# Local attention of a four-block transformer: adding the score masks by 64x64 quadrant products, with all engine orders and the bank list replaced

## The chip, the cores and the metric

One core of a Trainium2 chip runs the whole program. The metric is the device time of one execution in microseconds; three runs of the kernel before gave 722.02, 722.13 and 722.89 us, and their median, 722.13 us, is the time before.

## The reference, cut to what matters

The program computes, on x of shape (4, 512, 128), two stages with a residual each:

- xn = layernorm(x); x = x + causal_attention(xn) + local_transformer(xn). The causal attention has one head of width 64. The local transformer has 2 layers on batches of 1024 tokens in the reference's text, and runs here on 4 batches of 512 tokens; each layer has 8 heads of width 64.
- xn = layernorm(x); x = x + multi_query_attention(xn) (8 query heads of width 128, one key and one value head, no mask) + gated MLP(xn).

The change touches the local attention alone. A token of window i (64 tokens) looks at window i-1 and window i:

```
bk, bv = (look_around(bk), look_around(bv))        # keys of the window before and of this one: 128 keys
sim = einsum('bhwid,bhwjd->bhwij', bq, bk)
mask = (i < j) | (i > j + WINDOW) | (j == -1)
sim = where(mask, -finfo.max, sim)
attn = softmax(sim, axis=-1)
```

The kernel adds -1e30 to the masked scores instead of replacing them. The scores are sums in PSUM, TensorE's accumulators, so the mask is one more product into the same place: identity times mask matrix.

## The kernel before, in words

The kernel is one program of five engine streams. Each stream is a list of work items, taken from a text in which each letter is one item: `ORDER["PE"]` has 884 items for TensorE, and there are texts for ScalarE (ACT), VectorE (DVE), GpSimd (POOL) and the DMA queue of SyncE (SP). Lower-case letters are the local transformer ("w" kinds), upper-case letters the causal attention and the last stage ("a" kinds). No engine leaves its own order; what stands between the engines is semaphore waits. PSUM has 7 banks of 128 x 512 f32 for all products but one (`y_ps`), and the text `BANKS` has one digit for each of the 834 products that fill a bank. A product first waits until the item that used its bank before has been read by its last reader (class `Ring`, and the head of TensorE's loop). When it is done it raises `bank_filled` by 1, and its readers wait for a count, which is its place in TensorE's order plus one.

The local transformer has 2 layers x 4 batches x 2 groups of four heads = 16 units u. A unit makes, for each of its four token tiles of 128 tokens: query and key products (`wQK`, letter q), rotation and norm (DVE, then POOL: L564, L571 to L582, L590), four transposes (`wQT`, t, L1250), and the copies of these by ACT into QT and KT (L783, L784). Then come the scores.

One unit has four score items `wS` (letter s), so there are 64; two that belong together, T even and T odd, are a pair (32 pairs). A pair is half a sequence (t = 0 or 1), two token tiles of four heads: the even item is the bank of the heads in the upper 64 rows of QT, the odd item that of the lower 64 rows. A bank holds four blocks of 128 query rows x 128 keys. In the code before, each item of a pair issues a mask product of its own, over all 128 rows and 512 columns (L1261; at t = 0 as two halves of 256 columns, L1258 and L1259, since the first block of a sequence has another mask). The even item issues nothing else. The odd item, after its mask, waits for the copy of the last transposes (`wQT`, 2t+1) and issues 16 score products for both banks (L1272). They are 64x64 quadrants of the array: rows by the head h, columns by the window w, in the order (0,0), (1,1), (0,1), (1,0), each 64 rows deep, 64 query rows wide and 128 keys long. Each of these f32 products is two instructions in the trace, so a pair has 32.

After the scores, DVE takes the maxima of a bank (L1017), ACT the exponentials and their sums (L712, four of each), DVE the reciprocal (L1025), POOL scales (L596), TensorE transposes (`wTR`, r, L1281), ACT copies (L793), and TensorE multiplies with the values (`wAV`, v, L1298). All readers of a pair's banks wait for the odd item.

Between its even and its odd item the order before has other work: the odd item stands between 1 and 48 places behind the even one (28, 4, 19, 12, 1, ... in TensorE's order), 10.6 in the mean. The last `wS` is item 496 of 884 (counted from 0), the last output product of a unit (`wWO`) item 545. The second layer norm of the first batch (`aX1`, X, with L1098) is item 387; until then, the only upper-case work is the first causal attention and its inputs, and after it the last stage's heads are there to be put between.

Of the kernel before, what the change touches and what calls it, by code (L numbers as in the profile page):

```python
# [13 lines left out]
P = 128  # L14
B, N = 4, 512
NI = N // P
DQ = 64
DEPTH, HEADS, DH = 2, 8, 64
WIN = 64
# [7 lines left out]
MASKED = -1.0e30  # L27
# [16 lines left out]
NQB = 4  # L44
# [13 lines left out]
def f32(ap):  # L58
# [36 lines left out]
        "NVQKqsqSqSqSSppppNRKQRSSNtqKQtRqtsqtRqsNrOsRZRVSstqrtSqrtSRqvtrqSQRsKsvOpRVZtSqrtsqRtrqStqRssrpswrvS"  # L95
        "vppwtrqsrtsqRtvqtsqOrRVZrslsvsptpqtbqrtqrtsqgrggrssSwdvdvrtsqrdptpqtrqtsqfsRrwsvlvspptqwrbtqrtSqtqvr"
        "srgsgvgspdpdtqrdtsqrwtvqftrqsrRslvspspwtqrStbqrtsqvrtqrgsgsgvrsdtdqrdtpqtsqfrtsqpRrswsvlvrOtpqrtbqtr"
        "qtrqspgsgsgZwsvdvdtrqdrtpqptrqtsqrswsfvlvrsptpqwbtrqtqsvtsqrsrgsgrgvdddpwtrqtlqvtsfqrtsXqrsvrbpsppNw"
        "VQKQtrqgSgSgvrSrSQRtSRqRSROtRqSPStQRqOvRSRSsPOsRdtdPdRSrsOStRQfPtrRGtUrsSOSDpPrRpRsSswOvlRPvrSrQsbSG"
        "SUROrSRPSRQGOURDSPRrSODXgPgRgRSwNvdSdQdSvSOSKwfRPRSRQRSORSOPRSPRlROSGQRUPSbRSGSUSXQRSRSORVRSRPSGQRFS"  # L100
        "RSRSOSRQRSPRDSRSUSDQONRSRPRSORSRSPQRSDRgRgdgdSdSOSRQSKfPRSRSRSOQRSPRSRSRSOQRSPRSRSRSOQRSPRSRSRSOQRVP"
        "RSRFRSGSUSOQRSPRDRSRSOSRQPRSRSGRUSODRSPQRSRSXSORSRQPRSRNSRSGSUQOGRDPRSRSRSUSOQRKPRORSRSPSGSRQSRSRSRS"
        "UQOGRVPRSRFRSOSRSPQRDSRSRSUSDQODRSPRSRSRSOQRSPRSRSRSOQRSPRSRSRSORSRPRSORSRSPRORRPOPF"),
    "ACT": (
        "WWNhVWQKMWqWWEqEWEWpWqWpNqRWEhKWQRENtqKpQptREqtqtRehqNerOReRVEtqetrqERtErqvtrqQREKevOpRetVqrtEqRtreq"
        "tReqreEprevvpphtrqErtqRteqvteqOrRereVevtppqtbtqrerqtereqrgggevvrtEqretpqtrptqeqeRrhevvpptqertqrtbtqE"
        "vrqrevgggetpqretpqretvqtrqhrRevepeptqretqrtbqevrtqreEgggvrteqrtetqpqetrqpreRehvvreOtpqrtbqtrtrqpqeeg"
        "ggvevrtqertpqtprtqerqeJevhvretpqJpbtqtrqvtJeqrererJvgggetJqrtpqvtqrterqevrbpppNeVeQKQtqrgggEvErEQERr"
        "RERqREtOtRqEtERQqOvRREEeORetRrEeOREQttrRGterEOEprRpReEeOvRvrrQEbeEREOGreERQERGORRErEORgggEvRNEQvEOKE"
        "RERREQREOREORREROGEQRbEREGEQERREOERVRRYEGEQRREREEOREQRERREEQONERERREORREEQRERRgggEEORQEKERREREOQERRE"  # L110
        "REREOQERREREREOQERREREREOQERVYRRERGEEOQERRERREEORQERREGEREORQERREEOERREQRRNEREGEQOGERRREREEOQERKRORR"
        "EEGERQEREREREQOGERYVRREREOREQERREREEQOERERREREOQERREREREOQERREREREOERREREORREREORROY"),
    "DVE": (
        "TCNWWLhQKVWSqSTSqSINqITRLqIKIhQRNSTSILqKQRIqssqRiNhqiLsZRsSiRVIqSiSqRIIqvSqRsKsQiIvRZiSVqsIsqSRiqRsi"
        "qiswISivvwhqsIsqRiqvsiqsRZimisVsikvqqissqiiqSsswddvivIqdiqsqsfqiRwsihmvisvkqwiSqqvsqisIvssddiqdiqwiv"
        "qfqsRmsvishiskiwqiSqssqviqisIsdvdidqisqsfqiqsiswRimvhvkiqqqssqisiZswdvdivdqiqsqsiwqsifsmvihvkiqwqssv"
        "qJiqsisivdddiwJqmvqkfsqXisTqNvissLwiViQKQqSSSIvSIIQISRRISRqORISRSIqIRQqvSORSIsRIsiOdRdSdIisRsSiORIQf"
        "RGUSiISOIRRsSswiIiOvmRvkSQsIsSSiIRIOGSUSIRQIiRGOUSRRSIIOXTRNSwdSvdLSdSvQISIRIOwKfIRSRIRSQRIOISRIORSR"
# [8 lines left out]
        "TdddIIIIIIIImIIUbIIUIIITIIIIIIIIUIIIIIIIIdddIIIIIIIIIIIIIIIIIIIIUIIIIIIIIIUIIIITIIIIUIIIUIIIIIIIIIUI"  # L127
        "IIIIIIUIIIIIIIIIIIIIIIIIII"),
    "SP": (
        "pppppppJpHppppJpJJJpppFFFF"),  # L130
}


# [121 lines left out]
def build(nc, io):  # L255
    plan = Plan()
    ring = Ring(plan)
# [56 lines left out]
    with ExitStack() as ctx:  # L314
# [6 lines left out]
        bank = ctx.enter_context(nc.psum_tensor("bank", [P, RB, 512], F32))  # L321
# [1105 lines left out]
```

## Time and profile before

| | us |
|---|---|
| median of 3 runs | 722.13 |
| the profiled execution | 723.11 |
| its span, first to last instruction | 721.1 |
| TensorE (PE) busy | 676.5 (94%) |
| TensorE weight loads (PEld) busy | 547.5 (76%) |
| VectorE (DVE) busy | 581.3 (81%) |
| ScalarE (ACT) busy | 533.3 (74%) |
| GpSimd (POOL) busy | 499.5 (69%) |

The execution's time is 2.0 us longer than its span, which is what lies around the first and the last instruction. "Busy" of TensorE includes the modelled run-out of each product: a product of 512 columns is shown as 0.39 to 0.40 us long while products of that kind start 0.23 to 0.24 us apart. So the distance between starts, not the shown length, is what a product costs TensorE, and short waits don't show as idle time.

### The profile page before, as it was taken

To read this page: it belongs to the slowest core of one execution; us is meant where nothing else is said; L and a number is where in the kernel's file an instruction comes from. 1 tells how busy PE (TensorE), PEld (TensorE's weight loads), DVE (VectorE), ACT (ScalarE), POOL (GpSimd) and SP (SyncE) were. 2 spreads that over 40 slices of the span, in tenths; PEclk is the share of its full clock that TensorE was granted. 3 is DMA by queue.
4 is the path that set the end of the run, shared out by engine and by line. 5 is a ranking of instruction groups with operands and counts; after the bars stand their busy time and mean duration, and the time that the engine had idled before them with its cause. 6 is when DMAs were issued, how large, how long until landed. Compare 5 with 4: busy or idle time off the path is not lost.

```text
span 721.1 us, 15524 instructions
## 1 busy us (share of the span) xinstructions
PE 676.5 (94%) x5458; PEld 547.5 (76%) x5458; DVE 581.3 (81%) x1297; ACT 533.3 (74%) x1482; POOL 499.5 (69%) x618
## 2 busy tenths in 40 slices
PE   5677999999898999989999999999999999999996
PEld 3456878687676777757788887888888888888884
DVE  5987889788787888879797788899687878878763
ACT  5656897988988889896987676676766667667662
POOL 4997888999989989998868374464454454543451
PEclk9788999999999999999999999999999999999999
DMA  7300010000100000210100000000000000000000
GB/s 216 111 24 1 3 44 2 25 23 24 34 24 1 25 23 24 70 42 3 44 1 2 23 1 1 1 1 16 1 0 1 16 1 1 0 1 16 1 0 15
DMA packets 14988, 15.59 MB, mean 22 GB/s; under 512 B 1728, under 2 KB 12736, under 8 KB 14912
## 3 DMA queue, kind: packets, MB, share of 16 engines
q1 hardware_dynamic: 14912, 14.61, 7.2%
q8 instruction: 44, 0.72, 0.4%
q14 instruction: 32, 0.26, 0.1%
HBM read 7.26 MB, written 1.05 MB: 12 GB/s over the span
## 4 chain that ended last, share of the span: by engine, by line
PE 64%; DVE 6%; ACT 4%; POOL 4%; issue 2%; DVEq 0%; ACTq 0%; POOLq 0%
PE bank L219 15%; PE bank L220 14%; PE bank L221 14%; PE bank L1152 8%; PE bank L1298 3%; PE bank L1272 2%; PE bank L1281 2%; PE y_ps L219 1%; PE bank L1250 1%; PE y_ps L221 1%; PE y_ps L220 1%; ACT weights L712 1%; DVE rot_b L1010 1%; POOL weights L596 1%; DVE sumsq L992 1%
## 5 line engine op out<-in xcount | busy, mean ns | idle before, releaser
L602 POOL TENSOR_TENSOR weights<-weights,inv 128x512 f32<-128x512 f32 (+3 forms) x144 | 143.7, 1006 | 116.1 <-DVE inv L934 115.8
L705 ACT ACTIVATE weights<-bank,negmax 128x512 f32<-128x512 f32 (+3 forms) x144 | 98.4, 683 | 27.0 <-DVE negmax L927 8.1
L927 DVE TENSOR_REDUCE negmax<-bank 128x1 f32<-128x512 f32 (+3 forms) x144 | 94.9, 660 | 15.9 <-PE bank L221 12.5
L944 DVE TENSOR_TENSOR WL<-bank,WH 128x512 fp32r<-128x512 f32 (+3 forms) x144 | 94.0, 656 | 11.8 <-ACT WH L737 7.4
L712 ACT ACTIVATE weights<-bank,wnegmax 128x128 f32<-128x128 f32 x256 | 91.9, 389 | 12.8 <-DVE wnegmax L1017 3.1
L737 ACT CAST WH<-bank 128x512 fp32r<-128x512 f32 (+3 forms) x144 | 82.0, 577 | 23.5 <-PE bank L1152 23.3
L564 POOL TENSOR_TENSOR rot<-rot,rot_b 128x512 f32<-128x512 f32 x64 | 82.8, 1293 | 12.8 <-DVE rot_b L1010 12.6
L1152 PE MATMUL bank<-ident,weights 128*128 128x128 f32 x552 | 84.2, 273 | 1.5 <-DVE rot_b L1010 1.1
L1152 PEld LDWEIGHTS bank<-ident,weights 128*128 128x128 f32 x552 | 67.7, 140 | 18.4 <-DVE rot_b L1010 1.4
L596 POOL TENSOR_TENSOR weights<-weights,winv 128x512 f32<-128x512 f32 x64 | 67.4, 1055 | 6.6 <-DVE winv L1025 6.6
L620 POOL TENSOR_TENSOR HL<-gl,HH 128x512 fp32r<-128x512 f32 (+1 forms) x36 | 46.8, 1300 | 33.4 <-DVE gl L979 33.2
L590 POOL TENSOR_TENSOR rot<-rot,norm_inv 128x512 f32<-128x512 f32 x64 | 68.1, 1065 | 0.0
L219 PE MATMUL bank<-WH,VH 128*128 128x512 f32 (+1 forms) x176 | 62.8, 357 | 0.3 <-DVE WL L944 0.3
L220 PE MATMUL bank<-WL,VH 128*128 128x512 f32 (+1 forms) x176 | 62.0, 353 | 0.0
L221 PE MATMUL bank<-WH,VL 128*128 128x512 f32 (+1 forms) x176 | 62.0, 352 | 0.0
L219 PE MATMUL bank<-KH,QH 128*128 128x512 f32 x128 | 58.5, 457 | 0.1
L712 ACT ACTIVATION_READ_ACCUMULATOR weights<-bank,wnegmax 128x1 f32 x256 | 58.1, 227 | 0.0
L219 PE MATMUL bank<-w_h,hh 128*128 128x256 f32 (+1 forms) x128 | 52.1, 407 | 4.5 <-ACT weights L705 1.8
L992 DVE TENSOR_REDUCE sumsq<-sq 128x8 f32<-128x512 f32 x64 | 43.3, 677 | 13.7 <-ACT sq L765 9.6
L748 ACT CAST OH<-bank 128x512 fp32r<-128x512 f32 x26 | 15.3, 587 | 48.6 <-PE bank L221 48.6
L221 PE MATMUL bank<-KH,QL 128*128 128x512 f32 x128 | 50.6, 395 | 0.0
L220 PE MATMUL bank<-KL,QH 128*128 128x512 f32 x128 | 50.5, 395 | 0.0
(187 smaller groups left out, 1975.6 us busy)
## 6 DMA issues: line engine op xcount, KB each, us to landing
V<-V SPq DMA_DIRECT2D x32, 192.0 KB, 2.9
V<-l_w_all_in SPq DMA_DIRECT2D x6, 259.5 KB, 3.1
gl<-l_w_all_in SPq DMA_DIRECT2D x6, 259.5 KB, 3.1
x_tok<-l_x_in SPq DMA_DIRECT2D x4, 256.0 KB, 5.9
out_dram<-x_tok SPq DMA_DIRECT2D x4, 256.0 KB, 2.3
KT<-l_rotary_in SPq DMA_DIRECT2D x1, 512.0 KB, 4.2
tables<-l_w_all_in SPq DMA_DIRECT2D x1, 512.0 KB, 3.5
tables<-l_w_all_in SPq DMA_DIRECT2D x1, 448.0 KB, 3.3
```

The lines of the kernel that those rows point to most:

```text
L219: nc.tensor.matmul(out, lh, rh, start=start, stop=False)
L220: nc.tensor.matmul(out, lh, rl, start=False, stop=False)
L221: return nc.tensor.matmul(out, ll, rh, start=False, stop=stop)
L564: nc.gpsimd.tensor_tensor(rot[:, i, :], rot[:, i, :], rot_b[:, i % 2, :], ALU.add)\
L596: nc.gpsimd.tensor_tensor(w, w, k, ALU.mult).then_inc(wweights_ready, 1)
L602: nc.gpsimd.tensor_tensor(w, w, inv[:, T % 8:T % 8 + 1].to_broadcast([P, n]), ALU.mult)\
L705: nc.scalar.activation(weights[:, k, 0:n], ps[:, 0:n], ACT.Exp, bias=negmax[:, T % 8:T % 8 + 1], accum_out=rowsum[:, T % 8:T % 8 + 1]).the ...
L712: last = nc.scalar.activation(weights[:, k, c * P:(c + 1) * P], ps[:, c * P:(c + 1) * P], ACT.Exp, bias=wnegmax[:, T % 8, c:c + 1], accum_ ...
L737: nc.scalar.copy(dst, ps[:, 0:n * P].rearrange("p (k q) -> p k q", q=P)).then_inc(act_used, 1)
L927: nc.vector.tensor_reduce(negmax[:, T % 8:T % 8 + 1], bank[:, ring.bank(item), 0:n], AX_X, ALU.max, negate=True).then_inc(max_ready, 1)
L944: nc.vector.tensor_tensor(low, ps[:, 0:n * P].rearrange("p (k q) -> p k q", q=P), f32(high), ALU.subtract).then_inc(dve_used, 1)
L1152: last = nc.tensor.transpose(ps[:, k * P:(k + 1) * P], weights[:, slot_of[item], k * P:(k + 1) * P], ident[:])
```

## The change

There are two parts. First, the mask products. The even item now issues nothing and raises nothing; the odd item raises `bank_filled` by 2. It waits for both banks, for the mask constants and for the copy of the last transposes, then issues the masks of both banks as quadrant products (64 rows deep, from a 64x64 piece of the bf16 identity, 64 query rows wide, 512 columns long) and behind them the 16 score products as before. At t = 0 the two quadrants of window 0 have their masks in two halves of 256 columns, so a pair has 4 mask instructions at t = 1 and 6 at t = 0. The second mask matrix is now the same in its upper and lower 64 rows.

```
 elif kind == "wS":
     T = item[1]
     u, t = T // TU, T % TU // 2
+    if T % 2 == 0:
+        continue
     pe.wait_ge(consts_ready, 2)
-    mask_of = lambda m, n: masks[:, m:m + 1, :].to_broadcast([P, n, P])
-    if t == 0:
-        nc.tensor.matmul(ps[:, 0:2 * P], ident_bf[:], mask_of(1, 2), start=True, stop=False)
-        last = nc.tensor.matmul(ps[:, 2 * P:4 * P], ident_bf[:], mask_of(2, 2), start=False, stop=False)
-    else:
-        last = nc.tensor.matmul(ps[:], ident_bf[:], mask_of(2, 4), start=True, stop=False)
-    if T % 2:
-        pe.wait_ge(act_used, ring.act[("wQT", u, 2 * t + 1)])
-        ... (16 score products)
-    last.then_inc(bank_filled, 1)
+    pe.wait_ge(act_used, ring.act[("wQT", u, 2 * t + 1)])
+    quadrants = [(h, w, slice(h * DH, (h + 1) * DH), slice(w * WIN, (w + 1) * WIN),
+                  bank[w * WIN:(w + 1) * WIN, ring.bank(("wS", T - 1 + h)), :])
+                 for h, w in ((0, 0), (1, 1), (0, 1), (1, 0))]
+    for h, w, d, q, out in quadrants:
+        if t == 0 and w == 0:
+            for a in range(2):
+                nc.tensor.matmul(out[:, 2 * a * P:2 * (a + 1) * P], ident_bf[d, d],
+                                 masks[d, a + 1:a + 2, :].to_broadcast([DH, 2, P]), start=a == 0, stop=False)
+        else:
+            nc.tensor.matmul(out, ident_bf[d, d], masks[d, 2:3, :].to_broadcast([DH, 4, P]),
+                             start=True, stop=False)
+    for a in range(2):
+        i = 2 * t + a
+        for p in range(2):
+            c = (2 * a + p) * P
+            for h, w, d, q, out in quadrants:
+                k0 = max(2 * i + w - 1, 0) * WIN
+                last = nc.tensor.matmul(out[:, c:c + P], QT[d, (NI * u + i) % NQB, p, q],
+                                        KT[d, u % 2, p, k0:k0 + P], start=False, stop=a == 1 and p == 1)
+    last.then_inc(bank_filled, 2)
```

Second, all five order texts and the bank list are replaced. They have the same items in the same number. In TensorE's new order each even `wS` stands directly ahead of its odd one (distance 1 in all 32 pairs). The last `wS` is item 469 (496 before), the last `wWO` item 541 (545), the first `aX1` item 383 (387), the last `wW2` item 652 (654). The fourth first-stage layer norm (`aLN` 3, the fourth N, L857 and L1092) is TensorE's item 51 instead of 39, and DVE's item 53 instead of 49. Ahead of the last `wQK` TensorE has 70 upper-case items instead of 80, and POOL 41 instead of 44. The first lines of TensorE's text:

```
-        "NVQKqsqSqSqSSppppNRKQRSSNtqKQtRqtsqtRqsNrOsRZRVSstqrtSqrtSRqvtrqSQRsKsvOpRVZtSqrtsqRtrqStqRssrpswrvS"
+        "NVKQqqSqSqSpSpppNRKQRSSRNKQtqRtqtssqOtRSqZRVSssrSrSNvtqRKtqtRqtrqssOrRSRSZQVvssptwqtrqtRqSrRsstpqrvs"
```

## Rows read from the trace of the kernel before

**Rows 1.** The page: busy us, share of the span and instructions of each engine.
```profile
PE 676.5 (94%) x5458; PEld 547.5 (76%) x5458; DVE 581.3 (81%) x1297; ACT 533.3 (74%) x1482; POOL 499.5 (69%) x618
```

**Rows 2.** Stretches; busy us of PE, PEld, DVE, ACT, POOL; PE clock, DMA share, GB/s.
```profile
0.00:80.00 80.00, 55.02 (x373) 43.23 (x374) 64.30 (x159) 51.44 (x136) 62.80 (x90) 0.85 0.27 79
80.00:333.00 253.00, 241.37 (x2666) 189.08 (x2664) 211.89 (x472) 216.31 (x695) 233.05 (x319) 1.00 0.10 26
333.00:413.00 80.00, 78.51 (x747) 65.80 (x749) 64.66 (x150) 65.04 (x195) 56.53 (x72) 1.00 0.06 16
413.00:680.00 267.00, 266.97 (x1509) 222.10 (x1500) 217.21 (x472) 179.77 (x411) 133.66 (x125) 1.00 0.01 4
680.00:721.10 41.10, 34.59 (x179) 27.34 (x177) 23.20 (x49) 20.76 (x49) 13.41 (x13) 0.97 0.02 7
```

**Rows 3.** The chain that ended last, 140 to 333 us: shares by line.
```profile
by line: PE bank L219 10.1%; PE bank L221 7.5%; PE bank L220 7.4%; PE bank L1298 5.7%; issue 5.4%; PE bank L1272 4.3%; ACT weights L712 4.2%; PE bank L1281 4.2%; PE bank L1250 3.4%; POOL weights L596 3.4%; DVE sumsq L992 3.2%; DVE rot_b L10
```

**Rows 4.** Waits, 80 to 333 us: line, releaser, total us, times, longest.
```profile
PE bank L219 <- ACT weights L712: 2.3, 5, 0.7
PE bank L1250 <- POOL rot L590: 1.8, 1, 1.8
PE bank L219 <- DVE gl L979: 0.9, 1, 0.9
PE bank L219 <- DVE rot_b L1010: 0.9, 2, 0.6
POOL rot L564 <- DVE rot_b L1010: 5.2, 9, 0.9
POOL sumsq L571 <- DVE sumsq L992: 2.5, 4, 1.0
```

**Rows 5.** Groups of TensorE's products by form: busy us, mean ns, idle before.
```profile
L1272 PE MATMUL bank<-KT,QT 64*64 64x128 f32 x1024 | 35.3, 275 | 0.0
L1261 PE MATMUL bank<-masks,ident_bf 128*128 128x512 bf16 x32 | 12.5, 391 | 1.0 <-DVE rot_b L1010 0.7 <-ACT weights L712 0.3
```

**Rows 6.** Timeline of TensorE, a pair at t = 1: start us, length us.
```profile
223.35 0.39 PE L1261 MATMUL bank<-masks,ident_bf 128*128 128x512 bf16 x1
223.39 0.58 PE L219 MATMUL bank<-nH,w_h 128*128 128x512 f32 x1
223.81 0.39 PE L220 MATMUL bank<-nL,w_h 128*128 128x512 f32 x1
224.04 0.40 PE L221 MATMUL bank<-nH,w_l 128*128 128x512 f32 x1
224.28 0.39 PE L1261 MATMUL bank<-masks,ident_bf 128*128 128x512 bf16 x1
224.59 1.10 PE L1272 MATMUL bank<-KT,QT 64*64 64x128 f32 x32
225.63 0.46 PE L219 MATMUL bank<-nH,w_h 128*85 128x512 f32 x1
```

**Rows 7.** Timeline of TensorE, an even and an odd mask at t = 0.
```profile
228.06 0.27 PE L1258 MATMUL bank<-masks,ident_bf 128*128 128x256 bf16 x1
228.52 0.39 PE L220 MATMUL bank<-nL,w_h 128*128 128x512 f32 x1
...
237.37 0.27 PE L1258 MATMUL bank<-masks,ident_bf 128*128 128x256 bf16 x1
237.48 0.27 PE L1259 MATMUL bank<-masks,ident_bf 128*128 128x256 bf16 x1
237.68 1.10 PE L1272 MATMUL bank<-KT,QT 64*64 64x128 f32 x32
```

**Rows 8.** Timeline of TensorE, even masks that stand ahead of a wait.
```profile
52.66 0.39 PE L1261 MATMUL bank<-masks,ident_bf 128*128 128x512 bf16 x1
57.72 1.08 PE L1092 MATMUL bank<-ident,tokbuf 128*128 128x128 f32 x4 [4.67 <-DVE tokbuf L857]
...
193.75 0.51 PE L219 MATMUL bank<-w_h,hh 128*128 128x512 f32 x1 [0.74 <-ACT weights L712]
```

More of the change, by code:

```diff
@@ new lines @@
+    "POOL": (
+        "TBBWWWqTWqWIWqWIWIWTnqaIaIaIaqTqiqinqaIaIaIaiqqiqInqaiaiaIaqIqiIqinqaiaiaiaqqiIqinqamaiaIabqIqiqinqa"
+        "iadadadiqiqiqnqaiamaiaiqiqbqinqaiadadaqiqdqnqaiaimiaiaqiqbqiinqadadadaqiiqqnqaiamaiaiqibqiqinqadadad"
+        "aiqJiqqiJnqamaiaiabqiJqiqnqadadidaqaiqiqTmnqaiaibUaqIaqIiIqnIaIqIaUIiIaIaiIiiiIiimIIUiIIIiIIddbdIIdd"
+        "IdIIITIIIIIIIUmIbIIIIUIIIIIIIIUIIIIIIIIIdddIIITIIIIIIUIUIIIIIIIIIIIUIIIIIIIIIIIITIIIIUIIIIIUIIIIIIII"
+        "IIIUIIIIIIIIIIIIIIIIIIIIII"),
@@ new lines @@
+    "0645236421346214630321532054613062410341035140165302416521040630615061532056051654304253120351406213"
+    "5216430152416016502164250310635041621064062301345630215243651023546314013215014632065321042632164325"
+    "0462163521340461520430651346052310465230416541364015264320126453016253420154365210432103624152320345"
+    "6032450632045205362460356245106320462306432603426053450134502316425132510230523105630215602314065213"
+    "4056314560231450362513046253046125304612503416520346510236451246305124630125640315624031564203516420"
@@ L147 @@
+    "3516402351640235164025316402354601352460132456012354126045132604512360451230645132064513206451320614"
+    "3506214305621435601235461036254103625410632541063542061534206153240615342061534206153420631450623140"
+    "5623145603214506321450632145063214")
 class Plan:
@@ L1262, in _ @@
-                        if T % 2:
-                            pe.wait_ge(act_used, ring.act[("wQT", u, 2 * t + 1)])
-                            for a in range(2):
-                                i = 2 * t + a
-                                for p in range(2):
-                                    c = (2 * a + p) * P
-                                    for h, w in ((0, 0), (1, 1), (0, 1), (1, 0)):
-                                        d, q = slice(h * DH, (h + 1) * DH), slice(w * WIN, (w + 1) * WIN)
-                                        k0 = max(2 * i + w - 1, 0) * WIN
-                                        last = nc.tensor.matmul(bank[q, ring.bank(("wS", T - 1 + h)), c:c + P],
-                                                                QT[d, (NI * u + i) % NQB, p, q],
-                                                                KT[d, u % 2, p, k0:k0 + P], start=False,
-                                                                stop=a == 1 and p == 1)
@@ L1357, in _constants @@
     masks = np.stack([np.where(k > p, MASKED, 0.0),
-                      np.where((p < WIN) & (k > q) | (p >= WIN) & ((k > q + WIN) | (k < q)), MASKED, 0.0),
+                      np.where(k > q, MASKED, 0.0),
                       np.where((k > q + WIN) | (k < q), MASKED, 0.0)], 1)
```

67 lines of the change are left out of this document (27 added, 40 removed).

## The prediction

> **What bounds the kernel now.** I read the busy times first, then the same by stretch, then the chain, the waits, and at last the timeline of TensorE around single pairs of score items, since a busy share says nothing of what one product costs.
>
> TensorE is busy 94% of the span, but POOL, DVE and ACT have 69 to 81% as well [rows 1]. By stretch there are three regimes [rows 2]. From 413 to 680 us TensorE is busy 266.97 of 267 us, and no other engine over 217: there TensorE alone sets the time. From 333 to 413 it is nearly so (78.5 of 80). From 80 to 333 us TensorE has 241.4 of 253 us, but POOL has 233.1, and POOL's own waits in this stretch are short (its two longest groups 5.2 and 2.5 us [rows 4]): two engines are close to their limit. Up to 80 us nothing is: TensorE has 55 us of 80, DVE 64. That start and the last 41 us hold 31.5 of the 44.6 us in which TensorE is idle. All masks of the change lie ahead of 413 us, 27 of the 32 pairs ahead of 333.
>
> The chain says how far TensorE's time counts in the middle stretch. Between 140 and 333 us its named lines on TensorE add to 42.6% (10.1 + 7.5 + 7.4 + 5.7 + 4.3 + 4.2 + 3.4), and the rest goes through ACT's exponentials, DVE's rotation and POOL's scaling [rows 3]. So a microsecond taken off TensorE there is worth something between 0.43 and 1 us, if the order stays as it is; after 333 us it is worth one.
>
> **What a pair costs TensorE.** Starts are what counts. A 512-column product costs 0.23 us (223.81 to 224.04 [rows 6]). At t = 1 the even mask starts at 223.35 and the second product behind it at 223.81: 0.46 us for the mask and one product, so 0.23 (taken as 0.22 with the odd one below). The odd mask starts at 224.28, the score products at 224.59: 0.31 us, of which 0.22 is the 512 columns and 0.09 the change from the whole array to quadrants. The 32 score instructions then last 1.04 us to the next start, that is 0.13 us for four quadrants side by side, 0.032 us from one to the next. Masks of a t = 1 pair before: 0.22 + 0.31 = 0.53 us. At t = 0 the even mask costs 228.52 - 228.06 - 0.23 = 0.23 us, the odd one 0.31 (237.37 to 237.68), a half of 256 columns 0.11 [rows 7]: 0.54 us together.
>
> **After, at t = 1.** The change of the array's form moves ahead of the masks and costs its 0.09 us there. Then four masks of 512 columns start 0.03 us apart in four different quadrants. Behind them the first score product follows in the first quadrant, when its mask has run: 0.23 us. The stagger of the four is the stagger of the score products and adds nothing. Masks after: 0.32 us; saved 0.21.
>
> **After, at t = 0.** In order: first half in quadrant (0,0) at 0, second half at 0.11, (1,1) at 0.14, (0,1) at 0.17, (1,0) first half at 0.21, its second half at 0.32, run out at 0.43. The score product for that quadrant is the fourth, and would start 0.10 behind the first, so the whole is set back by 0.33 to 0.35 us. With the 0.09: 0.43; saved 0.54 - 0.43 = 0.11.
>
> No trace shows bf16 quadrants side by side. The bounds come from the nearest rows: at best all four together, as above; at worst one after another, 4 x 0.23 = 0.92 us instead of 0.45 for the two whole masks, 0.47 us lost per pair. I take the best end, since the score products of the same quadrants, with other weights for each, do run four abreast (1024 instructions of 275 ns have 35.3 us of busy time together [rows 5]).
>
> The score products load weights for (0,1) while (0,0), in the same upper 64 rows, still streams, and 32 of them fit into 1.04 us [rows 6]; they are the same quadrants in the same order, so this row is the nearest. A rule speaks against it: the Trainium skill, "TensorE: Matmul & The Clock Gate", Part 3: Packing small matmuls, says that a weight load overlaps with a running matmul only when its row group differs. By that rule the masks would go two by two and save nothing on TensorE, by the row they save 0.21 us at t = 1.
>
> **The sum of the masks.** 16 pairs of each kind: 16 x (0.21 + 0.11) = 5.1 us of TensorE time. Some even masks cost nothing before, since TensorE waited for something else right behind them; 52.66 (ahead of 4.67 us) and 192.63 (ahead of 0.74 us) are two of four [rows 8], and 4 x 0.22 = 0.9 us goes off. The five pairs after 333 us (three at t = 1, two at t = 0) save 3 x 0.21 + 2 x 0.11 = 0.85 us in full. The 27 before save 5.1 - 0.85 - 0.9 = 3.4 us of TensorE time, of which by the chain 0.43 to 1 counts; I take 0.6, low between the ends, as POOL is full there and its work is unchanged: 2.0 us. Masks together: 2.9 us.
>
> **The waits of the pair.** The odd item now puts its masks behind the wait for the copies of the transposes; before, only the score products stood behind it, and the mask ran first. What is queued behind is everything of TensorE. The new orders leave 4 to 31 bank-filling products between the last transposes and the pair, 9.4 in the mean (before 4 to 25, 10.3), so the least distance is the same, and before no score product began later than its mask asked for in the rows shown (0.31 and 0.20 behind it [rows 6, 7]). I cost this at nothing. If that cover were gone, each pair would expose the masks' 0.32 us, 10 us in 32 pairs. The even item's wait for its own bank now falls to the pair as well, but it falls 10.6 items later than before, so the bank is more likely free.
>
> **Banks and the new orders.** Before, the even item's bank was occupied by a finished mask for 10.6 items in the mean. 32 x 10.6 of about 490 items up to the last pair is 0.7 of 7 banks, held for nothing. What TensorE waits for in the middle is largely a bank: ACT's exponentials L712 2.3 us, DVE's L979 and L1010 0.9 each [rows 4], and waits too short to be idle come on top. With a tenth more banks I take 0.6 us. At the start, 4.67 us of TensorE's idle time is one wait for the fourth layer norm's `tokbuf` from DVE, with an odd mask ordered near it [rows 8]; the new order puts 12 more items of TensorE ahead of that place and only 4 more of DVE. Most of what follows is bound by DVE anyway (64 of 80 us [rows 2]), so of the 4.67 I take 0.9. Bounds for both: from 4.67 us lost, by one new wait of that size somewhere in an order that is new throughout, up to 4.67 + 2.3 + 0.9 + 0.9 = 8.8 us gained. Value taken: 1.5 us. Moved items cost no more than before by themselves: counts and forms are the same, and past 413 us any order keeps TensorE full. There are no new transfers.
>
> **Sum.** 2.9 + 1.5 = 4.4 us. Against the profiled execution: 723.1 (span 721.1 and 2.0 around it) - 4.4 = 718.7. The median of the runs lies 1.0 us below the profiled one: 722.1 - 4.4 = 717.7 us.
>
> **Rivals.**
> More: the whole 5.1 us counts, and the orders give 3.4 us in banks and start. For it: the waits of ACT, DVE and POOL in the middle all hang together with TensorE, and a shorter pair lets each start sooner. Against: POOL. 722.1 - 8.5 = 713.6 us.
> POOL holds the middle: then the 3.4 us there turn into idle time of TensorE, and only 0.85 us after 333 and 0.6 of the start stay. For it: 233 of 253 us, and waits of few us [rows 2, 4]. Against: its waits are for DVE, which waits for TensorE. 720.6 us.
> Two by two: the two quadrants of the same 64 rows follow one another, (0,0) then (0,1), so the masks take 2 x 0.23 = 0.46 us, as much as the two whole ones before. The masks save nothing, the orders 1.5 at best: 720.6 us, and 722 without these. For it: the scores, which run four abreast, are f32 products of 128 columns, the masks bf16 of 512. Against: the rows of the scores. (It is what the rule of the Trainium skill named above would bring.)
> Slower, by a new wait at the pair: masks and scores of two banks are now one block that begins only when both banks and the last copies are there, and has nothing of its own to run ahead. If on average 0.3 us is waited per pair (TensorE's waits for ACT's exponentials last 2.3 / 5 = 0.46 us [rows 4]), 32 x 0.3 = 9.6 us come on top of TensorE's time; less the 4.4, 727.3 us. It decides from 4.4 / 32 = 0.14 us per pair. For it: ACT has 216 of 253 us in the middle, and its copies are read at once. Against: the distances above, and that the wait existed before.
> The masks one after another: 32 x 0.47 = 15 us of TensorE's time added, less 1.5: 735.7 us.
>
> **How the numbers follow.** Chances: forecast 0.52, more 0.18, POOL holds 0.11, two by two 0.06, new wait 0.10, one after another 0.03. A measurement tells 0.2% (1.4 us) from no change, so "faster" is below 720.7. Faster: 0.52 + 0.18, about half of POOL and of two by two: 0.78. Same: the other half, and the near end of the new wait: 0.10. Slower: 0.12. The range goes from 713.0, a little below "more", to 721.8, which takes in POOL and two by two; outside are the two slower cases (0.13) and a little below.
>
> **What would show it.** Right: masks of 64x64 form with starts 0.03 us apart; 0.32 us from the first to the first score product less the change of form at t = 1, some 0.34 at t = 0; TensorE's busy time down by 4 to 5 us; 413 us, where TensorE becomes the only bound, reached about 4 us sooner; the 4.67 us wait shorter. Two by two would show as 0.46 us from first mask to first score product; one after another as 0.9. POOL holding would show as TensorE's idle time in the middle grown by 3 us. A new wait would show as idle time right ahead of the mask group, named for ACT's KT or a bank's reader. The forecast is wrong if the gain sits elsewhere, above all if the first 80 us move by more than 2 us either way.

## The result, and the profile after

The kernel after takes 731.09 us (median of four runs, 730.29 to 731.40); the kernel before, beside it, 722.16 us (four runs). The ratio is 1.0118, with a 95% interval of 1.0105 to 1.0131: the change makes the kernel slower by 1.2%. The forecast was 717.7 us, in a range of 713.0 to 721.8. It was wrong, in sign too.

The page of the kernel after: its head, busy times, and shares of the chain that ended last by engine. The profiled execution took 731.4 us, 2.2 more than its span.

```profile
span 729.2 us, 15688 instructions
PE 668.0 (92%) x5522; PEld 545.0 (75%) x5522; DVE 583.9 (80%) x1297; ACT 534.7 (73%) x1482; POOL 500.9 (69%) x618
PE 70%; DVE 8%; POOL 8%; ACT 8%; issue 4%; DMA 1%; SPq 1%; DVEq 0%; ACTq 0%; POOLq 0%
```

Against [rows 1], TensorE's work is 8.5 us less (676.5 to 668.0), more than the 4 to 5 us forecast. The span is 8.1 us longer all the same. TensorE's idle time went from 44.6 to 61.2 us: 16.6 us of new idle time is twice the gain.

The same stretches as in [rows 2], with the same columns:

```profile
0.00:80.00 80.00, 50.57 (x365) 39.80 (x369) 66.10 (x156) 50.72 (x135) 60.81 (x86) 0.83 0.27 79
80.00:333.00 253.00, 229.59 (x2625) 181.97 (x2617) 207.20 (x453) 212.95 (x688) 228.75 (x317) 0.99 0.10 26
333.00:413.00 80.00, 78.50 (x820) 66.74 (x819) 65.97 (x162) 61.52 (x193) 59.39 (x75) 1.00 0.06 16
413.00:680.00 267.00, 266.79 (x1507) 222.66 (x1506) 215.70 (x470) 183.03 (x410) 134.35 (x126) 1.00 0.01 4
680.00:721.10 41.10, 40.02 (x209) 32.50 (x208) 27.56 (x60) 25.29 (x58) 17.56 (x17) 1.00 0.00 1
```

TensorE is busy 4.5 us less in the first 80 us and 11.8 us less from 80 to 333. From 333 us on it is as full as before, and the last row is fuller only because the end now lies further on. So everything is lost ahead of 333 us. Part of the 11.8 is the masks' own saving; the other engines show the rest. Between 80 and 333 us POOL does 4.3, DVE 4.7 and ACT 3.4 us less than in [rows 2], though their work is the same: most of it now comes later.

What waited, 80 to 333 us (line, releaser, total us, times, longest), for [rows 4]:

```profile
DVE winv L1025 <- ACT weights L712: 11.7, 15, 2.1
POOL rot L564 <- DVE rot_b L1010: 9.0, 12, 2.6
PE bank L219 <- DVE rot_b L1010: 4.7, 8, 1.0
PE bank L1250 <- POOL rot L590: 4.5, 3, 2.6
```

POOL's wait for DVE's rotation rose from 5.2 to 9.0 us, TensorE's for the same from 0.9 to 4.7, and TensorE's for POOL's rotation from 1.8 to 4.5. None of these three lines is a mask or a score. They belong to the chain of a unit's query and key tiles, which the change doesn't touch except by its place in the orders. The longest group is another one: DVE's reciprocal waits 11.7 us for ACT's exponentials of the local scores, where in the kernel before it waited 4.3, so the work behind the scores stands otherwise too:

```profile
DVE winv L1025 <- ACT weights L712: 4.3, 5, 1.3
```

TensorE around a pair at t = 0 and one at t = 1 (start us, length us), for [rows 6, 7]:

```profile
246.46 0.40 PE L221 MATMUL bank<-HH,w_l 85*128 85x512 f32 x1
246.79 0.29 PE L1266 MATMUL bank<-masks,ident_bf 64*64 64x256 bf16 x1
246.80 0.40 PE L1269 MATMUL bank<-masks,ident_bf 64*64 64x512 bf16 x2
246.81 0.40 PE L1266 MATMUL bank<-masks,ident_bf 64*64 64x256 bf16 x3
247.04 1.05 PE L1277 MATMUL bank<-KT,QT 64*64 64x128 f32 x32
248.01 0.44 PE L1284 MATMUL bank<-ident,weights 128*128 128x128 f32 x2
...
249.86 0.39 PE L221 MATMUL bank<-w_h,hl 128*128 128x512 f32 x1
250.19 0.41 PE L1269 MATMUL bank<-masks,ident_bf 64*64 64x512 bf16 x4
250.43 1.04 PE L1277 MATMUL bank<-KT,QT 64*64 64x128 f32 x32
251.40 0.38 PE L219 MATMUL bank<-w_h,hh 128*128 128x256 f32 x1
```

From the first mask to the first score product it is 0.24 us at t = 1 and 0.25 at t = 0. From the product ahead to the first mask it is 0.33, of which 0.23 is that product and 0.10 the change of form. A pair's masks now cost 0.34 us at t = 1 and 0.35 at t = 0, where they cost 0.53 and 0.54; behind them the score block takes 0.97 us to the next start, where it took 1.04. The four masks start within 0.01 us, not 0.03 us apart as forecast. None of the 32 pairs shows idle time ahead of its masks. The new product does what it was made for.

### The profile page after: what moved, and what is told of

It reads as the page before. It is cut to its first block, busy times and chain, and to the rows that moved or that the text cites. A ratio compares the mean times of both kernels' runs of the same rounds, so it can differ in the third digit from the quotient of the medians.

```text
span 729.2 us, 15688 instructions
## 1 busy us (share of the span) xinstructions
PE 668.0 (92%) x5522; PEld 545.0 (75%) x5522; DVE 583.9 (80%) x1297; ACT 534.7 (73%) x1482; POOL 500.9 (69%) x618
## 4 chain that ended last, share of the span: by engine, by line
PE 70%; DVE 8%; POOL 8%; ACT 8%; issue 4%; DMA 1%; SPq 1%; DVEq 0%; ACTq 0%; POOLq 0%
PE bank L219 16%; PE bank L221 15%; PE bank L220 15%; PE bank L1152 8%; PE bank L1301 3%; PE bank L1277 2%; PE bank L1250 2%; ACT weights L712 2%; PE bank L1284 2%; POOL rot L564 2%; PE y_ps L219 1%; PE y_ps L221 1%; PE y_ps L220 1%; POOL rot L590 1%; POOL weights L596 1%
## 5 line engine op out<-in xcount | busy, mean ns | idle before, releaser
L602 POOL TENSOR_TENSOR weights<-weights,inv 128x512 f32<-128x512 f32 (+3 forms) x144 | 144.8, 1013 | 106.8 <-DVE inv L934 106.5
L590 POOL TENSOR_TENSOR rot<-rot,norm_inv 128x512 f32<-128x512 f32 x64 | 70.0, 1094 | 0.0
L221 PE MATMUL bank<-WH,VL 128*128 128x512 f32 (+1 forms) x176 | 61.2, 348 | 0.0
L219 PE MATMUL bank<-w_h,hh 128*128 128x512 f32 (+1 forms) x128 | 50.7, 396 | 7.5 <-DVE rot_b L1010 3.8
L951 DVE TENSOR_TENSOR OL<-bank,OH 128x512 fp32r<-128x512 f32 x26 | 17.9, 690 | 39.9 <-ACT OH L748 30.3
```

The source lines that it names most:

```text
L219: nc.tensor.matmul(out, lh, rh, start=start, stop=False)
L221: return nc.tensor.matmul(out, ll, rh, start=False, stop=stop)
L590: nc.gpsimd.tensor_tensor(r, r, k, ALU.mult).then_inc(norm_applied, 1)
L602: nc.gpsimd.tensor_tensor(w, w, inv[:, T % 8:T % 8 + 1].to_broadcast([P, n]), ALU.mult)\
```

## The experiments

The change has two parts, so first they were taken apart, two by two: masks whole or in quadrants, orders old or new. "Old" orders here are those of before with each even `wS` moved directly ahead of its odd one, since the quadrant masks need both banks at once. Times below are medians; that of the kernel before, taken again beside each group of runs, lay between 722.2 and 722.6 us, so a difference between two groups carries some 0.4 us.

### Quadrant masks in the old orders

The kernel after, with order texts and bank list of before, except:

```
 ORDER["PE"], first line
-"NVQKqsqSqSqSSppppNRKQRSSNtqKQtRqtsqtRqsNrOsRZRVS...
+"NVQKqqSqSqSSppppNRKQRSSNtqKQtRqtssqtRqNrOssRZRVS...
 BANKS: the even item's digit moves with it
```

> The new mask products, but the five orders and the bank list of before; only, each even score item is moved directly ahead of its odd one, with its bank. Theory A (the new orders lose the time, the quadrant masks themselves gain): 716 to 720 us, since four masks now start together and a pair should give up some 0.25 us of TensorE time, 8 us in all, of which the part before 333 us counts by about half. Theory B (the block of masks and scores, begun only when both banks and the last copies are there, loses the time): 728 to 733 us, as the changed kernel. If the middle stretch does not care for TensorE's time at all: 721 us.

Measured: 721.42 us (10 runs) beside 722.27 (16) for before, ratio 0.9989, interval 0.998 to 0.9999. With the old orders the masks don't slow the kernel; they gain a little. Of the kernels here that leave nothing out it is the fastest. (Its gain of 0.85 us is below the 0.2% that was set as what a few runs can tell; ten runs just tell it from nothing.)

### Whole masks in the new orders

```
 kernel after, wS: masks of before
-if T % 2 == 0:
-    continue
...
+mask_of = lambda m, n: masks[:, m:m + 1, :].to_broadcast([P, n, P])
 (and the two `start=True` products of 128 rows in each item)
```

> The mask products of before (whole array, one for each item), with the five orders and the bank list of the changed kernel. Theory A: 733 to 738 us, slower than the changed kernel by what the quadrant masks save. Theory B: 722 to 725 us, since the scores then have their masks as before. If the middle does not care for TensorE's time: 731 to 732.5.

Measured: 736.21 us (4 runs), ratio 1.0193 (1.0177 to 1.0208).

### Whole masks, even items moved

The kernel before with the order texts and the bank list of the first experiment, so that nothing but the place of the even items, and of their banks in the list, differs from before.

> The kernel before with its own orders, each even score item (mask and bank) moved directly ahead of its odd one, nothing else. Tells what the early even mask was worth. Theory A: 722 to 724 us (four even masks lose their cover, 0.9 us, and some banks are free earlier). Theory B: above 725 us, since the pair's two masks now stand together behind the waits.

Measured: 724.43 us (5 runs), ratio 1.0030 (1.0017 to 1.0043). To put the even mask directly ahead of the odd one costs 2.2 us by itself. That completes the square:

```
                    old orders   new orders   orders cost
whole masks           724.43       736.21        11.8
quadrant masks        721.42       731.09         9.7
masks gain              3.0          5.1
```

The sum of before to after is then 722.2 + 2.2 (even items moved) - 3.0 (quadrants) + 9.7 (orders) = 731.1 us. Each difference of two rows carries some 1.2 to 1.5 us (by the two intervals), so the masks' 3.0 and 5.1 are only just told apart; the orders' 9.7 and 11.8 stand far clear of it. The sign comes from the orders, and not from the masks.

### Old orders of the first experiment, local masks left out

```
 wS, old orders
-for h, w, d, q, out in quadrants:
-    ... (the mask products)
+    start=a == 0 and p == 0 in the score products
```

> As the first of these runs, with the mask products of the local scores left out altogether (the local attention is then unmasked). It takes off TensorE another 0.24 us a pair, 8 us in all. If TensorE's time counts in full: 8 us below the first run. By the chain's share (0.43 before 333 us, 1 after): 3.9 us below it. If POOL and the others hold the stretch before 333 us: 1.2 us below it (five pairs).

Measured: 719.85 us (6 runs), ratio 0.9970 (0.9958 to 0.9981). Without any local mask the kernel would be only 1.6 us below the first experiment, though TensorE's busy time falls by another 6.8 us (669.6 to 662.8). A microsecond of TensorE is worth 1.6 / 6.8 = 0.23 here, and 3.0 / 8.3 = 0.36 between whole masks and quadrants in the old orders (busy 677.9 and 669.6); both together 4.6 / 15.1 = 0.30. In the new orders it is more: 5.1 us for 7.9 less of busy time (675.9 and 668.0), 0.65.

### New orders up to a point, old ones behind it

Where does the loss of 9.7 us sit? All texts take the new order up to TensorE's item 69 (some 80 us), or up to item 258 (meant as 250 us; in the traces TensorE reaches it at 231), and behind it the old one, over the items that are left; two more kernels do the reverse. TensorE's first line for the first of them:

```
 ORDER["PE"]
-"NVKQqqSqSqSpSpppNRKQRSSRNKQtqRtqtssqOtRSqZRVSssrSrSNvtqRKtqtRqtrqssOrRSRSZQVvss...
+"NVKQqqSqSqSpSpppNRKQRSSRNKQtqRtqtssqOtRSqZRVSssrSrSNvtqRKtqtRqtrqssOrQvpRVZtSqr...
```

> Quadrant masks. The orders of the changed kernel up to TensorE's item 69 (about the first 80 us), then those of before for everything not done by then; four items at the seam change places. The run with the orders of before and quadrant masks gave 721.4, the changed kernel 731.1. In the traces POOL's fourth norm begins 4.9 us later than in the former by then. If a delay at the start goes through to the end: 725 to 727 us. If it is caught up in the middle, where every engine waits now and then: 721 to 723 us.

Measured: 725.95 us (4 runs), ratio 1.0046 (1.0031 to 1.0061): 4.5 us above the old orders. Its first norm on POOL is already 4.3 us late (table below), far ahead of the cut, so this is not a price of the cut.

> Quadrant masks. The orders of the changed kernel up to TensorE's item 258 (about 250 us), then those of before. In the traces the changed kernel lies 6.6 us behind at the norm of the eleventh unit (250 us) and 12.7 us behind at that of the thirteenth (300 us). If the stretch from 250 to 345 us loses what the first 80 do not: 727 to 729 us. If the loss is made before 250 us: 731. If after 345 us only: 721 to 723.

Measured: 730.80 us (4 runs), ratio 1.0113 (1.0098 to 1.0128): 4.9 us more, and 0.3 below the kernel after. That looks as if the other half of the loss arose between 80 and 231 us and nothing behind. The traces say otherwise. TensorE's idle time by stretch, us (length of the stretch less its busy time):

```
                         0:80   80:232  232:333  333:413   all
quadrants, old orders    24.9      8.9      6.9      1.6   48.9
new to 80 us             29.7      8.4      8.0      2.1   54.7
new to 231 us            28.5     11.3     10.2      2.7   59.1
after                    29.4     11.2     12.3      1.5   61.2
```

The rows from 232 to 333 us of the first, the third and the fourth:

```profile
232.00:333.00 101.00, 94.07 (x1037) 72.75 (x1036) 86.97 (x189) 84.65 (x270) 93.57 (x120) 1.00 0.12 33
232.00:333.00 101.00, 90.83 (x1019) 69.39 (x1015) 80.29 (x172) 87.15 (x264) 91.70 (x127) 1.00 0.14 37
232.00:333.00 101.00, 88.74 (x1019) 69.21 (x1018) 81.00 (x171) 84.88 (x260) 92.18 (x127) 0.99 0.13 37
```

The kernel after has 4.5 us more idle time than the old orders in the first 80 us, 2.2 more from 80 to 232, and 5.3 more from 232 to 333. The third kernel has the old orders behind 231 us and still 3.2 us more idle time there than the first (the second, which is late too but not cut there, has 1.1). So its cut has a price as well, which hides what the new orders behind it cost. (Ahead of 80 us the last three have the same orders and differ by up to 1.2 us, which is what such a difference of two executions carries.) So about half of the loss arises in the first 80 us; the other half lies between 80 and 333, by these rows more of it behind 232 than ahead.

> The counterpart: quadrant masks, the orders of before up to TensorE's item 69, then those of the changed kernel. If start and rest each lose their part: 731.1 less 4 to 5, 726 to 727.5 us, and the two losses add up to 9.7. If all of the loss is at the start: 721 to 722. If none is: 731.

Measured: 736.65 us (4 runs), ratio 1.0193 (1.0176 to 1.021). Replacing the bad start by the good one made it slower still, so the place of the cut had a price of its own. POOL's waits of this kernel, 80 to 120 us:

```profile
POOL rot L563 <- DVE rot_b L1009: 6.5, 2, 5.6
POOL weights L595 <- DVE winv L1024: 3.9, 1, 3.9
```

(Lines of these kernels stand one lower than in the kernel after.) Both waits stand right behind the seam. A second cut, at item 99 (some 105 us):

> Quadrant masks, the orders of before up to TensorE's item 99 (about 105 us), then those of the changed kernel; six items change places at the seam. The earlier seam at item 69 gave 736.7, but its trace had a gap of 9 us of its own right behind the seam. If the losses of start (4.5) and of 105 to 250 us (4.9) are separate and add up: 725.5 to 727 us. If the new rest is only good behind its own start: over 731.

Measured: 742.75 us (4 runs), ratio 1.0277 (1.0256 to 1.0297). It has one stall at its own seam, in which TensorE, ACT and DVE stand for 8.3 to 8.5 us, one behind the other and all behind POOL, which works through its queue from 101.3 to 109.6 us without a gap:

```profile
108.65 1.12 PE L1151 MATMUL bank<-ident,weights 128*128 128x128 f32 x4 [8.46 <-POOL weights L601]
109.86 0.37 ACT L704 ACTIVATE weights<-bank,negmax 128x128 f32<-128x128 f32 x1 [8.48 <-PE bank L1151]
110.35 0.16 DVE L933 RECIPROCAL inv<-rowsum 128x1 f32<-128x1 f32 x1 [8.25 <-ACT weights L704]
```

As a sum of start and rest from the other side these two runs are inconclusive. They show something else: how such a stall travels. Each unit has one norm on POOL (L571, L570 in these kernels); its start tells how far a kernel has come. Starts of the 1st, 4th, 5th, 9th, 11th and last of the 16, with the median time and that of the execution whose trace this is:

```
                         1st    4th     5th     9th     11th    last    median  traced
before                  34.54  99.34  119.67  204.19  246.94  371.93   722.2   723.1
quadrants, old orders   34.48  97.69  118.03  202.18  244.88  369.85   721.4   720.5
new to 80 us            38.82 102.46  122.83  207.06  250.30  375.84   726.0   726.6
new to 231 us           39.09 103.39  125.46  208.93  254.80  380.00   730.8   731.2
after                   38.71 103.47  125.50  208.95  251.77  370.09   731.1   731.4
old to 80, then new     34.48 108.32  130.38  213.58  256.42  374.78   736.7   736.4
old to 105, then new    34.25  97.57  134.82  218.46  261.30  378.18   742.8   740.3
```

Rows with the same orders behind a point can be compared there, and the starts belong to the traced execution, so they are set beside its time. "New to 80 us" has its first norm 4.3 us behind the old orders, its fifth 4.8, its last 6.0, and ends 6.1 later (4.5 by the medians). "Old to 105, then new" is 9.3 us behind after at the fifth, 9.5 at the ninth and eleventh, 8.1 at the last, and ends 8.9 later (11.7 by the medians). So little is made up on the way: most of the offset that arose at the head is carried through 250 us of other work.

### What in the start

Two differences in the first 80 us stand out. In the new orders POOL has three more items ahead of the first norm: one scaling of the causal attention (L602) and the remainders of two weight parts (L548). And the query and key tile (0,3) comes late on DVE and ACT. POOL of the kernel after, from 32 us:

```profile
32.60 0.60 POOL L602 TENSOR_TENSOR weights<-weights,inv 128x256 f32<-128x256 f32 x1
33.17 1.29 POOL L548 TENSOR_TENSOR w_l<-V,w_h 128x519 fp32r<-128x519 f32 x1
34.43 1.27 POOL L602 TENSOR_TENSOR weights<-weights,inv 128x384 f32<-128x384 f32 x1
36.42 1.10 POOL L548 TENSOR_TENSOR w_l<-gl,w_h 128x519 fp32r<-128x519 f32 x1 [0.72 <-ACT w_h L637]
37.49 1.02 POOL L559 TENSOR_TENSOR xrstd<-xvar,minus_half 128x4 f32<-128x4 f32 x1
38.71 0.29 POOL L571 TENSOR_SCALAR sumsq<-sumsq 128x32 f32<-128x32 f32 x1 [0.20 <-DVE sumsq L992]
```

In the kernel before one L602 and one L548 stand in that place, and the norm begins at 34.54:

```profile
31.16 0.62 POOL L602 TENSOR_TENSOR weights<-weights,inv 128x256 f32<-128x256 f32 x1
31.75 1.74 POOL L548 TENSOR_TENSOR w_l<-gl,w_h 128x519 fp32r<-128x519 f32 x1
...
34.54 0.29 POOL L571 TENSOR_SCALAR sumsq<-sumsq 128x32 f32<-128x32 f32 x1
```

First, these three items put ahead of the norm in the old orders (quadrant masks):

```
 ORDER["POOL"]
-"TBBWWWqTWqWIWqIWTnWaqWaIaqaITqIIqinq...
+"TBBWWWqTWqWIWqIWWIWTnaqaaqaITqIIqinq...
```

> Quadrant masks with the orders of before (721.4), and one edit in POOL's order: the remainders of weight parts 10 and 11 (L548, 1.1 to 1.7 us each in the trace of before) and the scaling of one tile of the first attention (L602) are put ahead of the first norm (L571), as the changed kernel has them; nothing else moves. In the changed kernel that norm begins 4.2 us later than before. If the start's loss is this queue on POOL: 724.5 to 726 us. If the loss of the start comes from DVE's or TensorE's order: 721 to 722.5.

Measured: 723.14 us (10 runs), ratio 1.0007 (0.9997 to 1.0016): 1.7 us above the old orders, where the whole new start costs 4.5. Its first norm begins at 38.09, its last at 373.61, 3.8 us late, and this traced execution ends 3.8 us after that of the old orders (724.31 and 720.49). The trace happened to be the slowest of ten runs here and the fastest of ten there, so the offset is carried in full and the medians still differ by only 1.7. POOL's queue at the start is thus a part of the loss: 1.7 of 4.5 us by the medians, 3.8 of 6.1 by the traced executions. Whether it is the smaller or the larger part stays open.

Then the repairs, in the kernel after. Tile (0,3) early:

```
 ORDER["ACT"]
-"WWNhVWKQMWqWWEqEpWpEWWqWNhRWKQEWqRRpEp...
+"WWNhVWKQMWqWWEqEpWpEWWqWNqhRWKQEWRRpEp...
 ORDER["DVE"]
-"TCNWWLhKQWVSqSTSqSINqILITRhKQRqSRSINIT...
+"TCNWWLhKQWVSqSTSqSINqILITqRhKQRSRSINIT...
```

> The changed kernel with one item moved in two orders: the fourth token tile's sums and rotation of unit 0 (wQK 0,3), on DVE ahead of the second batch's splits of h, K, Q and of the first weights' remainder, on ACT ahead of the copies of hh, K and Q, as in the orders of before. In the traces POOL's first norm waits for this item and begins 3.8 us later than with the orders of before. If that is the loss of the start and it goes through: 727 to 728.5 us. If DVE's work only changes places, with the later batch's products late instead: 730 to 732.

Measured: 734.40 us (4 runs), ratio 1.0156 (1.0135 to 1.0178): 3.3 us slower than after. The first norm still begins at 39.09. The same with POOL's norm early as well:

```
 ORDER["POOL"]
-"TBBWWWqTWqWIWqWIWIWTnqaIaIaIaqTqiqinq...
+"TBBWWWqTWqWIWqWITnWaqIWaIaIaIqTqiqinq...
```

> The changed kernel with the first norm early on all three engines: the fourth tile's sums on DVE and ACT as in the run that moved them alone (734.4), and on POOL the first norm ahead of weight parts 10 and 11 and of one tile's scaling. If POOL's place of the norm was the start's loss: 726 to 728 us, and below the former run by 4 or more. If the new orders are bound otherwise by then: 730 to 734.

Measured: 737.36 us (4 runs), ratio 1.0199 (1.0182 to 1.0216). Now the first norm is in time, at 35.03, and the second comes at 69.71 instead of after's 63.13, since POOL ran dry between them. POOL in this kernel:

```profile
59.75 1.28 POOL L563 TENSOR_TENSOR rot<-rot,rot_b 128x512 f32<-128x512 f32 x1 [8.63 <-DVE rot_b L1009]
```

That is the rotation of the second unit's first tile, so this tile was moved forward too, on three engines:

```
 ORDER["PE"]    -...RNKQtqRtqt...  +...RNtqKQRtqt...
 ORDER["ACT"]   -...pENKQtqRtt...  +...pENtqKQRtt...
 ORDER["DVE"]   -...INITILKQqR...  +...INITIqLKQR...
```

> The changed kernel with its start laid as before on all four engines: the fourth tile's sums early on DVE and ACT, the first norm early on POOL (as in the run that gave 737.4), and now also the first product of unit 1 (wQK 1,0) ahead of the third batch's K and Q on TensorE, ACT and DVE. In the 737.4 run POOL stood dry for 8.6 us at 51 us, waiting for that product's rotation. If POOL's queue and this product's place were the start's loss: 726 to 728 us, the changed kernel's 731.1 less the 4.5 of the start. If something else of the new start holds it: 731 to 737.

Measured: 739.28 us (4 runs), ratio 1.0233 (1.0214 to 1.0253). TensorE in this kernel now stands for POOL's scaling:

```profile
43.70 0.90 PE L1151 MATMUL bank<-ident,weights 128*128 128x128 f32 x3 [3.50 <-POOL weights L601]
```

Each repair put its item earlier, and each made the kernel slower. So what in the new start costs the rest beside POOL's share (2.8 us by the medians) stays open; neither "one tile is late" nor "POOL's norm is late" is its whole cause as it stands, since moving them earlier brought other waits and not the time back.

### What in the middle

Is one engine the bound between 80 and 333 us? In the old orders with quadrant masks, POOL's load and DVE's load were each made lighter, with all orders kept.

```
 POOL's norm, second Newton step
-link(tt(y, t, y, ALU.mult))
-... (6 instructions, 96 in all)
```

> Quadrant masks with the orders of before (721.4), and the second Newton step of the query and key norm left out: POOL issues 6 instead of 12 small instructions in each of 16 norms, some 2 us less each, 32 us in all; the norms are then less exact. If POOL's queue sets the pace from 80 to 340 us (12 of the 16 norms): 700 to 708 us, with TensorE or DVE next. If TensorE or DVE sets it: 719 to 721. It also tells how much of the middle a microsecond of POOL is worth, against the 0.2 us that a microsecond of TensorE was worth when the masks were left out.

Measured: 717.81 us (4 runs), ratio 0.9932 (0.9917 to 0.9947).

```
 DVE's rotation, second half of the sine product left out
-for half in range(2):
+for half in range(1):
```

> Quadrant masks with the orders of before (721.4), and DVE's second half of the sine product left out (one of the two L1010 instructions, 0.37 us, in each of 64 tiles: 24 us of DVE; half of rot_b is zero). With 8 us of TensorE's masks left out the time fell by 1.6 us, with 32 us of POOL's by 3.6. If DVE, which POOL waits for most, is what the middle hangs on: 705 to 712 us. If no single engine's work is: 718 to 720.5.

Measured: 717.39 us (4 runs), ratio 0.9932 (0.9916 to 0.9949). The busy times of the pages of three kernels: the old orders with quadrant masks,

```profile
PE 669.6 (93%) x5522; PEld 544.9 (76%) x5522; DVE 582.3 (81%) x1297; ACT 532.4 (74%) x1482; POOL 499.1 (69%) x618
```

the one with POOL lighter,

```profile
PE 668.2 (93%) x5522; PEld 545.2 (76%) x5522; DVE 582.8 (81%) x1297; ACT 532.9 (74%) x1482; POOL 477.1 (67%) x522
```

and the one with DVE lighter:

```profile
PE 668.6 (94%) x5522; PEld 544.0 (76%) x5522; DVE 564.4 (79%) x1234; ACT 532.2 (74%) x1482; POOL 499.1 (70%) x618
```

22.0 us less on POOL give 3.6 us of time, 17.9 less on DVE give 4.0, and the masks' 6.8 less on TensorE gave 1.6. That is 0.16, 0.23 and 0.23 us for each: none of the three is the bound by itself in these orders, and none is free. ACT was not made lighter. The numbers fit a chain that passes from engine to engine in a fixed order; they don't show its links. (Both edits act in all 16 units, so in the start too.)

So what the new orders lose in the middle should show as waits between engines, and does. In the old orders with quadrant masks (lines one lower):

```profile
POOL rot L563 <- DVE rot_b L1009: 5.1, 9, 0.9
PE bank L218 <- DVE rot_b L1009: 1.0, 2, 0.7
PE bank L1249 <- POOL rot L589: 2.0, 2, 1.9
```

with the new orders up to 80 us, and up to 231:

```profile
POOL rot L563 <- DVE rot_b L1009: 5.9, 11, 0.8
POOL rot L563 <- DVE rot_b L1009: 8.9, 13, 2.6
```

5.1 us in the old orders, 5.9 and 8.9 here, 9.0 in the kernel after. TensorE's wait for POOL's rotation in the kernel after, 4.5 us in three pieces, lies wholly between 232 and 333 us. The longest of POOL's waits, 2.6 us with the new orders up to 231 and in the kernel after, here in the latter:

```profile
119.78 1.29 POOL L564 TENSOR_TENSOR rot<-rot,rot_b 128x512 f32<-128x512 f32 x1 [2.61 <-DVE rot_b L1010]
```

In the table the kernel with new orders to 231 us falls back against the one with new orders to 80 from 0.93 us at the 4th norm to 2.63 at the 5th, where this gap lies. But at the 6th it is only 0.75 us behind (145.38 and 144.63): the two lists have their norms in other places there, and the gap's 1.7 us are not carried on. No single item was moved to test a gap of the middle, so which items cost the time there stays open.

## Why the prediction was wrong

**"Moved items cost no more than before by themselves", and the value of +1.5 us for banks and orders.** This is the step that failed. Counts and forms are indeed the same, and what past 413 us was said of TensorE being full held (266.79 of 267). But ahead of 333 us an item has no cost "by itself": it costs what is queued behind it on its engine and who waits for that. The new orders cost 9.7 us with the new masks and 11.8 with the old. The forecast took their value from a wait that would get shorter and from banks held for less time. Their lower bound was 4.67 us lost, "one new wait of that size", taken from the longest row at hand. The loss was twice that bound: in the traces with quadrant masks TensorE's idle time grew by 4.5 us in the first 80 us, by 2.2 up to 232 and by 5.3 up to 333. The range left out even the bound itself: 722.1 - 2.9 + 4.67 = 723.9 us lies above its end of 721.8.

**The start, +0.9 us.** The fourth layer norm's wait of 4.67 us [rows 8] is gone, as foreseen. TensorE's L1092 in the kernel after:

```profile
27.89 1.09 PE L1092 MATMUL bank<-ident,tokbuf 128*128 128x128 f32 x4 [5.61 <-DVE tokbuf L857]
42.84 1.09 PE L1092 MATMUL bank<-ident,tokbuf 128*128 128x128 f32 x4 [2.79 <-DVE tokbuf L857]
```

The fourth now waits for nothing, but the second and the third wait 5.61 and 2.79 us, where they waited 1.37 and 0.44. Two rows for 12 places on TensorE were read where five queues were rewritten. The prediction had named its own tripwire, the first 80 us moving by more than 2 us, and they moved by 4.5.

**The masks on TensorE, 5.1 us of its time.** The mechanism was right, the size too small: 8.5 us of busy time, 8.3 in the pair of kernels that differ by nothing else. At t = 1 the masks cost 0.34 us (0.32 forecast), saving 0.19. At t = 0 they cost 0.35, not 0.43, and save 0.19, not 0.11: the second half in a quadrant did not set the scores back. And the score block behind them is shorter by 0.07 us, which the forecast left out. 32 x (0.19 + 0.07) = 8.3 us.

**Time for TensorE's time, 0.6 before 333 us.** By the chain's shares [rows 3] it should have been at least 0.43 there, and 0.52 with the five pairs behind counted in full. With the old orders it was 0.36 over the whole kernel for this change, 0.23 for the rest of the masks and 0.30 for both together; the last is below that floor by more than its interval. With the new orders it was 0.65. So the chain's share of an engine was no floor here, and the worth of a microsecond hung on the orders; why it is more in the new ones was not tested. In the forecast two errors met, too little saved and too much counted of it: without the 0.9 us for the even masks its masks would have been 0.6 x (5.1 - 0.85) + 0.85 = 3.4 us, near the 3.0 measured in the old orders by luck.

**"The even mask ahead of a wait", 0.9 us.** Taken off TensorE's time, this was a deduction of 0.5 us of the kernel's. Moving the even masks to their odd ones costs 2.2 us with whole masks. TensorE's busy time changes little by it (676.5 and 677.9). That fits even masks that had been laid in places where they cost nothing; it was not shown by itself.

**The rivals.** "Slower, by a new wait at the pair" gave the sign and nothing else: masks and scores stand in one block without idle time ahead, and the first experiment, which has the same block, isn't slower. "Two by two" is ruled out by the 0.24 us, and "one after another" too. "POOL holds the middle" is half right: TensorE's gain did partly turn into idle time, but a lighter POOL gives back no more than a lighter DVE. What no rival named was the relaid orders themselves.

**Two terms hidden in one number.** Masks and orders were forecast as one sum of 4.4 us, with the larger uncertainty in the smaller term. Set apart, the masks and their place were forecast at 2.9 us and gave 3.0 - 2.2 = 0.8, which is 2 us of the miss; the orders were forecast at +1.5 and gave -9.7, which is the other 11.

## What to carry to other kernels

Where every engine runs a fixed list, a relaid list can be the larger half of a change, as here, and has to be tried by itself, with the product change in the old list beside it. A microsecond saved on even the busiest engine came back here as 0.2 to 0.4 in one set of lists and as 0.65 in another, while an offset of 4 to 9 us at the head was carried nearly whole to the end of its execution. Cutting over from one list to the other finds the place of a loss only roughly, since a cut can bring a stall of its own: check it by each stretch's idle time and by whether the offset stands ahead of the cut. And set starts from a trace beside the time of that same execution, not beside the median.

## What the runs showed of the hardware

bf16 quadrant products of 512 columns run four abreast: at 250.19 four of them start within 0.01 us, and the scores behind them 0.24 us later, which is what one product of 512 columns takes (0.23 [rows 6]). The weight loads in between:

```profile
250.18 0.11 PEld L1269 LDWEIGHTS bank<-masks,ident_bf 64*64 64x64 bf16 x4 [0.37 <-ACT KT L784]
250.21 1.01 PEld L1277 LDWEIGHTS bank<-KT,QT 64*64 64x64 f32 x32
```

The four quadrants lie in two halves of 64 rows, two in each, and the first weight load of the scores begins at 250.21, while all four masks stream. At t = 0 six instructions, with two in each of two quadrants, take 0.25 us together. The rule weighed in the prediction (the Trainium skill, "TensorE: Matmul & The Clock Gate", Part 3: Packing small matmuls) lets a weight load overlap with a running matmul only when its row group differs. The prediction's estimate by that rule was 0.46 us from first mask to first score; the trace does not agree, with 0.24 us, and the measurement decides.

TensorE's granted clock stayed low for a long time at the start. Rows of 5 us of the kernel after, from 30 to 55 (busy times, clock, DMA share, GB/s):

```profile
30.00:35.00 5.00, 3.33 (x8) 2.27 (x8) 4.81 (x13) 3.23 (x7) 5.00 (x5) 0.50 0.17 53
35.00:40.00 5.00, 2.15 (x9) 1.65 (x9) 4.92 (x10) 2.11 (x6) 3.78 (x7) 0.50 0.00 0
40.00:45.00 5.00, 1.14 (x5) 0.71 (x4) 4.27 (x19) 3.30 (x9) 4.38 (x11) 0.50 0.31 81
45.00:50.00 5.00, 3.47 (x11) 2.81 (x11) 2.01 (x2) 1.16 (x3) 5.00 (x6) 0.50 0.00 1
50.00:55.00 5.00, 5.00 (x62) 4.16 (x61) 3.92 (x8) 3.50 (x10) 1.44 (x2) 0.98 0.02 3
```

With 1.1 to 3.5 us of work in each row the granted clock is 0.50, the 1.2 GHz level, for 20 us on end, and at 0.98 in the row behind, where TensorE is busy throughout. In the kernel before two of these four rows are at 0.84 and 0.85. In the first experiment, the fastest whole kernel, they are at 0.54, 0.50, 0.50 and 0.76, so a low clock for most of this time does not by itself make the start slow. The third group of four layer norm transposes lasts 1.09 us (42.84) where it lasted 0.70 in the kernel before and 1.09 in the first experiment. What the clock adds to the start's 4.5 us was not measured by itself.
